# TensorE multiplies ones by ones at the start of ten stages of a four-layer decoder

## The chip, the cores and the metric

The kernel runs on one core of a Trainium2 chip, as one program with one launch. The metric is the device time of an execution in microseconds, the median over several. Times, clocks and rows are those of the profiler on that core.

## What is computed

The input x is [8, 256, 128] in float32, with a context of [8, 64, 128] and three masks. Twelve blocks follow each other, each a pre-norm residual step:

```python
x = x + L0_attn(_layernorm(x), ...)      # 16 heads of 8, softplus queries and keys
x = x + L0_xattn(_layernorm(x), ctx_1024, ...)
x = x + L0_ffn(_layernorm(x), ...)
x = x + L1_attn(_layernorm(x), ...)      # a scan over time
x = x + L1_xattn(_layernorm(x), ctx_1024, ...)
x = x + L1_ffn(_layernorm(x), ...)
x = x + L2_attn(_layernorm(x), ...)      # 16 heads of 64, 4 of keys
x = x + L2_xattn(_layernorm(x), ctx_1024, ...)
x = x + L2_ffn(_layernorm(x), ...)       # attention over the chosen half of the rows
x = x + L3_attn(_layernorm(x), ...)      # 16 heads of 8, causal, rotary
x = x + L3_xattn(_layernorm(x), ctx_1024, ...)
x = x + L3_ffn(_layernorm(x), ...)       # eight experts, one for each row
```

`_layernorm` takes mean and variance of each row of 128 and has no weights. So every block begins with the same step: the rows of x are normalised, then turned (128 rows by 128 features) by TensorE, then multiplied by the first weights.

## The kernel before, in words

x stays in SBUF all the time as 16 tiles of 128 rows. Each block of the model is a stage: it allocates its own SBUF and PSUM tiles and semaphores, opens one block with a program for each engine, and ends with a barrier of all engines (`Stage.close`, L68). Names of tiles start with the stage: l0a, l0x, l0f, l1a, l1x, l1f, l2a, l2xs, temp, l2x, l2f, l3a, l3x, l3f. The model's L2_xattn runs as three of these: l2xs takes statistics of the scores, temp makes a temperature for each head, l2x attends. Weights are fetched in three groups ahead of the stages that use them, and a stage waits for them on its semaphore `loaded`.

Within a stage the batches (8, of 256 rows) are taken singly, in pairs ("lanes") or four at a time. Order on an engine is the order of the program text. Engines meet in semaphores alone, and TensorE writes PSUM banks that VectorE or ScalarE empty.

The start of a stage, the same everywhere (class `Norm`, L149):
- VectorE takes moments of the first rows (`take_moments`, L177: lines 183, 187, 189), GpSimd raises variance plus epsilon to the power -1/2 (`pool`, L204), VectorE normalises the rows (`norm_rows`, L195), for one to four batches in turn.
- GpSimd also clears tiles that need it (the values' tiles in the attention stages).
- TensorE waits for `loaded`, then for the normalised rows (`Norm.wait`, L206), and turns them: L971 in the narrow attention (`rows_turned`), L384 in the wide one, L1445 in the cross attention, L2306 in l1a, L2528 in l2f, L2841 in l3x, L3291 in l3f.
- ScalarE copies the turned rows to SBUF, and TensorE multiplies them by the first weights: L980, L393, L1450, L2312, L2534, L2850, L3296.

Three starts differ. In the cross attention (`cross_attention`, L1656, run as l1x, l2xs and l2x) TensorE first makes the keys kT of all batches from the context (L1693), which ScalarE copies (L1705); it then waits for that copy before the loop. In l3x (L3076) the context is normalised first and turned at L3123, and the rows of x are normalised twice. In the narrow attention (`narrow_attention`, L708, run as l0a and l3a) GpSimd clears ten tiles between the first variance and VectorE's first rows, and the score products that follow (L943) use 32 rows of TensorE's 128.

A float32 product is two instructions (passes) in the trace, so a count of x8 is four products of the program. A bf16 product is one.

`onesb` is a tile of ones, [128, 128] in bf16, set once before the first stage (L4446).

Of the kernel before, what the change touches and what calls it, by code (L numbers as in the profile page):

```python
# [148 lines left out]
class Norm:  # L149
# [55 lines left out]

    def wait(self, eng, i):  # L206
        eng.wait_ge(self.xn_done, QT * i + QT)


class SelfLane:  # L210
# [497 lines left out]
def narrow_attention(nc, g, name, wts, spec):  # L708
# [51 lines left out]
    second = [st.ps(f"second{i}") for i in range(W)]  # L760
# [62 lines left out]
    with nc.Block(f"{name}_block") as block:  # L823
# [94 lines left out]

        @block.tensor
        def _(pe):  # L920
            pe.wait_ge(loaded, 16)
            pe.wait_ge(set_up, SETUP)

# [332 lines left out]
def self_attention(nc, g, name, wts, spec):  # L1256
    if spec["d"] == 8:
        narrow_attention(nc, g, name, wts, spec)
        return

    LANES = 2
    nk, rope = spec["kchunks"], spec["rope"]
    st = Stage(nc, name)
    w, loaded = wts.of, wts.loaded
    spread = spec["d"] == 8
    wo = st.sb("wo", [128, 4 * D]) if spread else w("o")
    wo_clear, wo_in = st.sem("wo_clear"), st.sem("wo_in")
    ktab = st.sb("ktab", [128, nk, S])
    turned = st.sb("turned", [128, nk, S])
    phase = st.sb("phase", [128, 4, nk])  # L1270
    tables, step = st.sem("tables"), st.sem("step")

    lanes = [SelfLane(st, n, LANES, g, w, wo, ktab, spec) for n in range(LANES)]

    with nc.Block(f"{name}_block") as block:
        @block.sync
        def _(sp):
            for ln in lanes:
                ln.sync_setup(sp)
            if spread:  # L1280
                o0 = wts.at["o"][0]
                sp.wait_ge(wo_clear, 1)
                for gr in range(4):
                    for j in range(4):
                        r = 32 * gr + 8 * j
                        sp.dma_start(wo[32 * j:32 * j + 8, gr * D:gr * D + D], wts.dram[r:r + 8, o0:o0 + D])\
                            .then_inc(wo_in, 16)

        @block.gpsimd
        def _(pool):  # L1290
            if spread:
                pool.memset(wo[:, :], 0.0).then_inc(wo_clear, 1)
            for ln in lanes:
                ln.pool_setup(pool)
            pool.wait_ge(loaded, 16)
            for ln in lanes:
                ln.nrm.pool(pool, 0)
            batches(pool, [(ln.pool_start, ln.pool_items, ln.STEPS) for ln in lanes])

        @block.tensor  # L1300
        def _(pe):
            pe.wait_ge(loaded, 16)
            if spread:
                pe.wait_ge(wo_in, 256)
            batches(pe, [(ln.tensor_start, ln.tensor_items, ln.STEPS) for ln in lanes])

        @block.scalar
        def _(act):
            if not rope:

                act.wait_ge(tables, 1)
                act.activation(phase[:, 1, :], phase[:, 0, :], ACT.Sin).then_inc(tables, 1)
                act.activation(phase[:, 2, :], phase[:, 0, :], ACT.Sin, scale=0.5).then_inc(tables, 1)
            batches(act, [(ln.scalar_start, ln.scalar_items, ln.STEPS) for ln in lanes])

        @block.vector
        def _(v):
            v.wait_ge(loaded, 16)
            if not rope:


                v.tensor_scalar(phase[:, 3, :], w("bias"), 0.0, -2 * np.pi, ALU.min, ALU.max).then_inc(step, 1)
                v.wait_ge(step, 1)
                v.tensor_scalar(phase[:, 3, :], phase[:, 3, :], np.pi, 3.1415925, ALU.add, ALU.min)\
                    .then_inc(step, 1)
                v.wait_ge(step, 2)
                v.tensor_scalar(phase[:, 0, :], phase[:, 3, :], -3.1415925, None, ALU.max).then_inc(tables, 1)
                v.wait_ge(tables, 3)
                v.tensor_tensor(phase[:, 3, :], phase[:, 2, :], phase[:, 2, :], ALU.mult).then_inc(step, 1)
                v.wait_ge(step, 3)  # L1330
                v.tensor_scalar(phase[:, 2, :], phase[:, 3, :], 2.0, -1.0, ALU.mult, ALU.add).then_inc(step, 1)
                v.wait_ge(step, 4)
                for c in range(nk):
                    v.tensor_scalar(turned[:, c, :], w("turn"), phase[:, 1, c:c + 1], None, ALU.mult)\
                        .then_inc(step, 1)
                for c in range(nk):
                    v.wait_ge(step, 5 + c)
                    v.scalar_tensor_tensor(ktab[:, c, :], w("cos"), phase[:, 2, c:c + 1], turned[:, c, :],
                                           ALU.mult, ALU.subtract).then_inc(tables, 1)
                v.wait_ge(tables, 3 + nk)  # L1340
            for ln in lanes:
                v.wait_ge(ln.v_set, 1)
                ln.nrm.take_moments(v, 0)
            for ln in lanes:
                ln.nrm.norm_rows(v, 0)
            batches(v, [(ln.vector_start, ln.vector_items, ln.STEPS) for ln in lanes])
    st.close()
# [308 lines left out]
def cross_attention(nc, g, name, wts, mode):  # L1656
# [16 lines left out]
    with nc.Block(f"{name}_block") as block:  # L1673
        @block.sync
        def _(sp):
            for ln in lanes:
                ln.sync_setup(sp)

        @block.gpsimd
        def _(pool):  # L1680
            for ln in lanes:
                ln.pool_setup(pool)
            for ln in lanes:
                ln.nrm.pool(pool, 0)
            pool.wait_ge(kT_done, 1)
            with pool.Fori(0, B // LANES) as i:
                in_turn(*(ln.pool(pool, i) for ln in lanes))

        @block.tensor
        def _(pe):  # L1690
            pe.wait_ge(loaded, 16)

            pe.matmul(kps[:, :], w("k"), g["ctxT"][:, :, :], start=True, stop=True).then_inc(kT_filled, 1)  # L1693
            pe.wait_ge(kT_done, 1)
            if mode == "stats":
                pe.wait_ge(w1s_done, 3)
            with pe.Fori(0, B // LANES) as i:
                in_turn(*(ln.tensor(pe, i) for ln in lanes))

        @block.scalar  # L1700
        def _(act):
            act.wait_ge(loaded, 16)
            act.activation(qbias[:, :], w("qb"), ACT.Copy, scale=SCALE).then_inc(set_up, 1)
            act.wait_ge(kT_filled, 1)
            act.activation(kT[:, :, :], kps[:, :].rearrange("p (b k) -> p b k", b=B), ACT.Identity, bias=w("kb"))\  # L1705
                .then_inc(kT_done, 1)
            act.wait_ge(set_up, 1)
            with act.Fori(0, B // LANES) as i:
                in_turn(*(ln.scalar(act, i) for ln in lanes))

        @block.vector
        def _(v):
            v.wait_ge(loaded, 16)
            if mode == "stats":

                for f, n in enumerate((SC * S, S, (SC - 1) * S)):
                    v.tensor_scalar(w1s[:, f * 64:f * 64 + 64], w("w1")[:, f * 64:f * 64 + 64], 1.0 / n, None,
                                    ALU.mult).then_inc(w1s_done, 1)
            for ln in lanes:
                v.wait_ge(ln.v_set, 1)  # L1720
                ln.nrm.take_moments(v, 0)
            for ln in lanes:
                ln.nrm.norm_rows(v, 0)

            v.wait_ge(kT_done, 1)
            if mode == "stats":
                v.tensor_reduce(ksum[:, :], kT[:, :, :], AX.X, ALU.add).then_inc(ksum_done, 1)
                v.wait_ge(ksum_done, 1)
            with v.Fori(0, B // LANES) as i:
                in_turn(*(ln.vector(v, i) for ln in lanes))  # L1730
# [502 lines left out]
def L1_attn(nc, g, wts):  # L2233
# [24 lines left out]
    lanes = [Lane(st, n, HB) for n in range(HB)]  # L2258
# [19 lines left out]
    with nc.Block("l1a_block") as block:  # L2278
# [16 lines left out]

        @block.tensor
        def _(pe):
            pe.wait_ge(loaded, 16)

            def turn(hf):  # L2300
# [401 lines left out]
def L2_ffn(nc, g, wts):  # L2702
# [7 lines left out]
    with nc.Block("l2f_block") as block:  # L2710
        @block.sync
        def _(sp):
            for ln in lanes:
                ln.T.credit(sp)

                sp.sem_inc(ln.sub_done, ln.SR)
# [11 lines left out]

        @block.tensor
        def _(pe):  # L2730
            pe.wait_ge(loaded, 16)
            with pe.Fori(0, B // LANES) as i:
                in_turn(*(ln.tensor(pe, i) for ln in lanes))
# [342 lines left out]
def L3_xattn(nc, g, wts):  # L3076
# [18 lines left out]
    with nc.Block("l3x_block") as block:  # L3095
# [21 lines left out]

        @block.tensor
        def _(pe):
            pe.wait_ge(loaded, 16)  # L3120
            pe.wait_ge(cstep, 2 * CT + 2)
            for t in range(CT):
# [46 lines left out]
def L3_ffn(nc, g, wts):  # L3169
# [45 lines left out]
    rps = st.ps("rps")  # L3215
# [16 lines left out]
    with nc.Block(f"{name}_block") as block:  # L3232
# [48 lines left out]

        @block.tensor
        def _(pe):
            pe.wait_ge(loaded, 16)
            with pe.Fori(0, B // LANES) as b:
                for ln in range(LANES):
# [1228 lines left out]
```

## Time and profile before

| | |
|---|---|
| median of 3 runs | 2538.42 us (2532.01 to 2539.28) |
| the profiled execution | 2532.22 us |
| its span, first to last instruction | 2530.4 us |
| mean granted clock of TensorE | 0.885 of full |
| TensorE busy (matmuls) | 1982.7 us, 78% |
| VectorE busy | 1640.1 us, 65% |
| ScalarE busy | 1062.9 us, 42% |
| GpSimd busy | 943.5 us, 37% |

Rows name PE (TensorE's matmuls), PEld (its weight loads), DVE (VectorE), ACT (ScalarE), POOL (GpSimd). A row of the timeline has the start in us from the span's start, the time from the first start to the last end of a merged group, engine, line and operation, output and inputs by the names of the program, shapes and count, and in brackets the idle time before it with what ended it. A row of a windows view has a stretch, its length, the busy time of each engine in it with the number of instructions, the mean granted clock of TensorE (1.00 is 2.4 GHz, 0.50 is 1.2 GHz), and the DMA traffic.

### The profile page before, as it was taken

To read this page: it belongs to the slowest core of one execution; us is meant where nothing else is said; L and a number is where in the kernel's file an instruction comes from. 1 tells how busy PE (TensorE), PEld (TensorE's weight loads), DVE (VectorE), ACT (ScalarE), POOL (GpSimd) and SP (SyncE) were. 2 spreads that over 40 slices of the span, in tenths; PEclk is the share of its full clock that TensorE was granted. 3 is DMA by queue.
4 is the path that set the end of the run, shared out by engine and by line. 5 is a ranking of instruction groups with operands and counts; after the bars stand their busy time and mean duration, and the time that the engine had idled before them with its cause. 6 is when DMAs were issued, how large, how long until landed. Compare 5 with 4: busy or idle time off the path is not lost. (4 is left out here: it accounts for less than half of the span.)

```text
span 2530.4 us, 42115 instructions
## 1 busy us (share of the span) xinstructions
PE 1982.7 (78%) x13174; PEld 1350.3 (53%) x13174; DVE 1640.1 (65%) x4360; ACT 1062.9 (42%) x2667; POOL 943.5 (37%) x1388
## 2 busy tenths in 40 slices
PE   5996589997588538999995476767996999999732
PEld 2554358886564215656652243554664665666532
DVE  5774757776788886666659888766763446464611
ACT  2663445554334224464463433322443545445310
POOL 3550246664301105544444321213663325252422
PEclk7998689999899758999997688887998999999867
DMA  1003311111300000000000000000000000000121
GB/s 37 1 2 153 139 29 20 21 20 15 145 1 0 0 0 1 1 0 0 0 1 0 0 1 0 0 0 1 1 2 5 1 1 0 0 0 0 50 61 54
DMA packets 34066, 48.54 MB, mean 19 GB/s; under 512 B 3488, under 2 KB 29222, under 8 KB 33296
## 3 DMA queue, kind: packets, MB, share of 16 engines
q1 hardware_dynamic: 23872, 38.63, 4.4%
q0 software_dynamic: 7888, 7.22, 1.8%
q8 instruction: 70, 1.15, 0.2%
q10 hardware_dynamic: 2176, 1.05, 0.1%
q14 instruction: 60, 0.49, 0.1%
HBM read 37.95 MB, written 9.01 MB: 19 GB/s over the span
## 5 line engine op out<-in xcount | busy, mean ns | idle before, releaser
L2980 ACT ACTIVATE l3x_lane_p<-l3x_lane_s,l3x_lane_nmax 128x192 f32<-128x192 f32 (+1 forms) x256 | 119.0, 470 | 114.3 <-DVE l3x_lane_nmax L3037 114.3
L337 POOL TENSOR_TENSOR l2a_lane_p<-l2a_lane_p,l2a_lane_weight 128x512 f32<-128x512 f32 (+1 forms) x128 | 105.8, 827 | 110.9 <-DVE l2a_lane_weight L673 107.8
L2826 POOL TENSOR_TENSOR l3x_lane_pc<-l3x_lane_p,l3x_lane_rec 128x128 f32<-128x128 f32 x128 | 51.1, 399 | 256.7 <-DVE l3x_lane_rec L3044 255.3
L573 ACT ACTIVATE l2a_lane_p<-l2a_lane_r,l2a_lane_nmax 128x128 f32<-128x128 f32 (+1 forms) x256 | 106.1, 428 | 45.4 <-DVE l2a_lane_nmax L661 45.3
L435 PE MATMUL l2a_lane_r<-l2a_lane_kbd,l2a_lane_q 128*128 128x256 f32 (+1 forms) x256 | 109.4, 512 | 0.0
L2827 POOL TENSOR_TENSOR l3x_lane_p<-l3x_lane_p,l3x_lane_rec 128x512 f32<-128x512 f32 (+1 forms) x128 | 105.7, 826 | 0.0
L1153 DVE TENSOR_REDUCE l0a_nmax<-l0a_first 128x2 f32<-128x512 f32 x128 | 82.5, 687 | 35.0 <-PE l0a_first L943 33.1
L3037 DVE TENSOR_REDUCE l3x_lane_nmax<-l3x_lane_s 128x2 f32<-128x640 f32 (+1 forms) x128 | 87.9, 687 | 24.9 <-PE l3x_lane_s L2892 24.2
L2886 PE MATMUL l3x_lane_s<-l3x_lane_k,l3x_lane_q 64*128 64x320 f32 (+1 forms) x512 | 89.9, 428 | 8.8 <-ACT l3x_lane_p L2980 8.5
L943 PE MATMUL l0a_first<-l0a_km,l0a_q 32*128 32x512 f32 x256 | 90.5, 704 | 0.8 <-DVE l0a_nmax L1153 0.8
L393 PE MATMUL l2a_lane_r<-l2a_lane_xnT,L_attn_weights 128*128 128x256 f32 x384 | 90.5, 391 | 0.0
L661 DVE TENSOR_REDUCE l2a_lane_nmax<-l2a_lane_r 128x2 f32<-128x512 f32 (+1 forms) x128 | 71.0, 556 | 28.1 <-PE l2a_lane_r L439 24.7
L1089 ACT ACTIVATE l0a_pt<-l0a_second 128x512 f32<-128x512 f32 x128 | 69.5, 595 | 46.0 <-PE l0a_second L963 45.9
L1153 DVE TENSOR_REDUCE l3a_nmax<-l3a_first 128x2 f32<-128x256 f32 (+1 forms) x128 | 65.5, 554 | 35.5 <-PE l3a_first L955 34.0
L963 PE MATMUL l0a_second<-l0a_qv,l0a_ka 32*128 32x256 f32 x512 | 81.4, 411 | 7.3 <-ACT l0a_pt L1089 7.3
L1089 ACT ACTIVATE l3a_pt<-l3a_second 128x384 f32<-128x384 f32 x128 | 55.8, 488 | 62.8 <-PE l3a_second L963 62.8
L3691 POOL TENSOR_TENSOR l0f_zrstd<-l0f_zveps,l0f_half 128x1 f32<-128x1 f32 x39 | 41.9, 1075 | 100.9 <-DVE l0f_zveps L4155 100.9
L393 PEld LDWEIGHTS l2a_lane_r<-l2a_lane_xnT,L_attn_weights 128*128 128x128 f32 x384 | 71.1, 193 | 14.4 <-DVEq L597 4.6
L943 PE MATMUL l3a_first<-l3a_km,l3a_q 32*128 32x256 f32 (+1 forms) x256 | 76.4, 559 | 1.2 <-DVE l3a_nmax L1153 0.8
L2328 PE MATMUL l1a_y<-l1a_diag,l1a_state 128*128 128x128 f32 x512 | 65.7, 284 | 13.6 <-DVE l1a_state L2429 13.5
L3809 PE MATMUL l0f_a<-L_ffn_weights,l0f_turned 128*128 x312 | 75.5, 386 | 0.8 <-ACT l0f_turned L3973 0.8
L2908 PE MATMUL l3x_lane_t<-sb_ident,l3x_lane_p 128*128 128x128 f32 x384 | 68.5, 288 | 5.5 <-POOL l3x_lane_p L2827 5.5
(802 smaller groups left out, 6009.7 us busy)
## 6 DMA issues: line engine op xcount, KB each, us to landing
L_ffn_weights<-L_ffn SPq DMA_DIRECT2D x1, 13435.0 KB, 36.0
l3f_w<-L_ffn_W SPq DMA_DIRECT2D x16, 256.0 KB, 4.2
L_attn_weights<-L_attn SPq DMA_DIRECT2D x1, 2449.0 KB, 11.0
L_xattn_weights<-L_xattn SPq DMA_DIRECT2D x1, 2114.0 KB, 19.7
L_ffn_weights<-L_ffn SPq DMA_DIRECT2D x16, 128.0 KB, 3.8
l0f_rows<-l0f_act SPq DMA_DIRECT2D x1, 1056.0 KB, 6.3
l0f_rowv<-L_ffn SPq DMA_DIRECT2D x1, 1024.0 KB, 4.8
l0f_acc<-sb_x SPq DMA_DIRECT2D x1, 1024.0 KB, 5.4
```

What stands on the lines that cost most here:

```text
L337: pool.tensor_tensor(P[:, :, 0:n], P[:, :, 0:n], by[:, i % self.PR, :].unsqueeze(2).to_broadcast([128, 2, n]), ALU.mult).then_inc(self.p_d ...
L393: mm = pe.matmul(R.bank(k)[:, r * S:(r + 1) * S], w(key + "r" * r)[:, c * 128:c * 128 + 128], xnT[:, :], start=True, stop=True)
L435: mm = pe.matmul(so, self.q_sb[:, u * self.nq // self.NP, qt * 128:qt * 128 + 128], self.kbd[:, kh:kh + 2, 0:n], start=True, stop=not self ...
L573: e = act.activation(self.P[m][:, hh, 0:n], R.bank(k)[:, hh * S:hh * S + n], ACT.Exp, bias=self.nmax[:, m, hh:hh + 1], accum_out=self.sums ...
L943: mm = pe.matmul(so, q_sb[n // 2 % 2][32 * t:32 * t + 32, chunk(n % 2), 128 * qt:128 * qt + 128], km[n // 2 % 2][32 * t:32 * t + 32, :, n ...
L963: return pe.matmul(second[i % W][:, c0:c1], ka[m // 2 % 2][32 * t:32 * t + 32, v, m % 2, 128 * kt:128 * kt + 128], qv[m % 2][32 * t:32 * t ...
L1089: act.activation(PT[G % 4][:, t, 0:c1], second[i % W][:, 0:c1], ACT.Exp).then_inc(exped, 1)
L1153: v.tensor_reduce(nmax[n % 2][:, qt, r:r + 17:16], first[i % W][:, :].rearrange("p (v k) -> p v k", v=2)[:, :, 0:k], AX.X, ALU.max, negate ...
L2827: pool.tensor_tensor(P[:, :, SC:n], P[:, :, SC:n], by.to_broadcast([128, 2, n - SC]), ALU.mult).then_inc(self.p_done, 1)
L2886: pe.matmul(self.scores[:, j * 512:j * 512 + n], self.q_sb[lo:lo + 64, u, qt * 128:qt * 128 + 128], self.k_sb[lo:lo + 64, u, 0:n], start=T ...
L2980: e = act.activation(self.P[m][:, hh, 0:n], self.scores[:, hh * 512:hh * 512 + n], ACT.Exp, bias=self.nmax[:, m, hh:hh + 1], accum_out=sel ...
L3037: v.tensor_reduce(self.nmax[:, i % self.PR, :], self.scores[:, :].rearrange("p (j k) -> p j k", j=2)[:, :, 0:n], AX.X, ALU.max, negate=Tru ...
```

## The change

A function `awake` issues n matmuls of ones by ones (stationary 128 by 128, moving 512 columns read from the same tile four times) into one given PSUM bank, each as a product of its own (`start` and `stop`), with no semaphore. It is called at the start of TensorE's program, before any wait, at six places: narrow attention (12), wide attention (8), l1a (8), l2f (8), l3x (12), l3f (10). At the seventh, the cross attention, it comes after the kT product and before the wait for kT's copy (8). As the narrow attention runs in two stages and the cross attention in three, that is ten stages and 94 matmuls. The bank is one that the stage uses later, and the first real product into it starts anew, so no value of the output depends on what the ones leave.

```diff
--- before.py
+++ after.py
@@ -205,6 +205,12 @@
 
     def wait(self, eng, i):
         eng.wait_ge(self.xn_done, QT * i + QT)
+
+
+def awake(pe, g, bank, n):
+
+    for _ in range(n):
+        pe.matmul(bank, g["onesb"][:, :], g["onesb"][:, :].unsqueeze(1).to_broadcast([128, 4, 128]), start=True, stop=True)
 
 
 class SelfLane:
@@ -918,6 +924,7 @@
 
         @block.tensor
         def _(pe):
+            awake(pe, g, second[0][:, :], 12)
             pe.wait_ge(loaded, 16)
             pe.wait_ge(set_up, SETUP)
 
@@ -1299,6 +1306,7 @@
 
         @block.tensor
         def _(pe):
+            awake(pe, g, lanes[0].T.bank(0)[:, :], 8)
             pe.wait_ge(loaded, 16)
             if spread:
                 pe.wait_ge(wo_in, 256)
@@ -1691,6 +1699,7 @@
             pe.wait_ge(loaded, 16)
 
             pe.matmul(kps[:, :], w("k"), g["ctxT"][:, :, :], start=True, stop=True).then_inc(kT_filled, 1)
+            awake(pe, g, lanes[1].scores[0][:, :], 8)
             pe.wait_ge(kT_done, 1)
             if mode == "stats":
                 pe.wait_ge(w1s_done, 3)
@@ -2295,6 +2304,7 @@
 
         @block.tensor
         def _(pe):
+            awake(pe, g, yps[0][:, :], 8)
             pe.wait_ge(loaded, 16)
 
             def turn(hf):
@@ -2728,6 +2738,7 @@
 
         @block.tensor
         def _(pe):
+            awake(pe, g, lanes[0].scores[0][:, :], 8)
             pe.wait_ge(loaded, 16)
             with pe.Fori(0, B // LANES) as i:
                 in_turn(*(ln.tensor(pe, i) for ln in lanes))
@@ -3117,6 +3128,7 @@
 
         @block.tensor
         def _(pe):
+            awake(pe, g, lanes[1].scores[:, 0:512], 12)
             pe.wait_ge(loaded, 16)
             pe.wait_ge(cstep, 2 * CT + 2)
             for t in range(CT):
@@ -3281,6 +3293,7 @@
 
         @block.tensor
         def _(pe):
+            awake(pe, g, rps[:, :], 10)
             pe.wait_ge(loaded, 16)
             with pe.Fori(0, B // LANES) as b:
                 for ln in range(LANES):
```

## Rows read from the trace of the kernel before

**Rows 1.** Page, parts 1 and 2: busy us, and the clock in 40 slices.

```profile
PE 1982.7 (78%) x13174; PEld 1350.3 (53%) x13174; DVE 1640.1 (65%) x4360; ACT 1062.9 (42%) x2667; POOL 943.5 (37%) x1388
...
PEclk7998689999899758999997688887998999999867
```

**Rows 2.** Windows: us; PE, PEld, DVE, ACT, POOL busy (count), clock, DMA, GB/s.

```profile
740.40:743.07 2.67, 0.00 (x0) 0.00 (x1) 1.27 (x2) 0.00 (x0) 0.01 (x1) 1.00 0.00 0
956.99:960.40 3.41, 3.41 (x10) 2.69 (x9) 0.76 (x2) 0.38 (x1) 0.63 (x1) 0.50 0.00 0
38.90:62.70 23.80, 23.04 (x59) 10.41 (x56) 14.20 (x29) 4.60 (x10) 11.87 (x18) 0.50 0.00 1
```

**Rows 3.** Timeline, PE: bf16 products of 512 columns in stage l1f.

```profile
933.57 0.63 PE L2032 MATMUL l1f_lane_ups<-l1f_wq,l1f_lane_xqT 128*128 128x512 bf16 x1
934.00 0.63 PE L2032 MATMUL l1f_lane_gps<-l1f_wq,l1f_lane_xqT 128*128 128x512 bf16 x1
```

**Rows 4.** Windows as rows 2: six stages, block start to first matmul.

```profile
643.44:648.04 4.60, 0.00 (x0) 0.03 (x1) 4.12 (x25) 1.50 (x2) 3.43 (x14) 0.50 1.04 443
952.23:955.62 3.39, 0.00 (x1) 0.03 (x1) 2.27 (x12) 0.00 (x0) 2.46 (x6) 0.70 0.00 0
1564.38:1567.85 3.47, 0.00 (x1) 0.01 (x1) 2.21 (x12) 0.00 (x0) 2.65 (x6) 0.50 0.00 0
1743.35:1749.82 6.47, 0.00 (x0) 0.03 (x1) 5.92 (x16) 0.00 (x0) 5.21 (x12) 0.50 0.07 11
1935.97:1942.91 6.94, 0.00 (x0) 0.03 (x1) 2.54 (x13) 0.00 (x0) 3.27 (x8) 0.55 0.13 40
2389.28:2394.95 5.67, 0.00 (x0) 0.01 (x1) 4.73 (x23) 0.00 (x0) 4.85 (x9) 0.61 0.36 114
```

**Rows 5.** Windows as rows 2: first work of l1x and l2xs.

```profile
746.24:752.23 5.99, 5.82 (x16) 3.77 (x16) 4.07 (x12) 1.72 (x4) 3.21 (x3) 0.50 0.00 0
1325.35:1332.50 7.15, 5.68 (x11) 2.38 (x12) 6.07 (x23) 2.58 (x6) 4.08 (x8) 0.52 0.00 0
```

**Rows 6.** Timeline, PE: first matmuls of stage l0a.

```profile
23.03 0.66 PE L971 MATMUL l0a_mixed<-sb_ident,l0a_xn 128*128 128x128 f32 x2 [12.47 <-POOL l0a_v L844]
```

**Rows 7.** Timeline, PE: transposes of l3a's first and second batch.

```profile
1749.82 0.66 PE L971 MATMUL l3a_mixed<-sb_ident,l3a_xn 128*128 128x128 f32 x2 [8.56 <-POOL l3a_v L844]
...
1756.48 0.44 PE L971 MATMUL l3a_mixed<-sb_ident,l3a_xn 128*128 128x128 f32 x2 [0.82 <-DVE l3a_xn L195]
```

**Rows 8.** Windows as rows 2: projections L980 of these two batches.

```profile
1751.02:1754.80 3.78, 3.78 (x9) 3.06 (x10) 0.76 (x2) 0.00 (x0) 0.60 (x1) 0.50 0.00 0
1757.39:1759.40 2.01, 1.99 (x8) 1.44 (x8) 1.90 (x10) 0.00 (x0) 0.13 (x1) 1.00 0.04 8
```

**Rows 9.** Timeline, PE: first work of stages l1a and l3x.

```profile
649.98 3.48 PE L2312 MATMUL l1a_lane_ps<-l1a_u,L_attn_weights 128*128 128x256 f32 x8
...
1942.91 1.09 PE L3123 MATMUL l3x_lane_s<-sb_ident,l3x_raw 128*128 128x128 f32 x4 [8.98 <-DVE l3x_raw L3152]
```

**Rows 10.** Timeline, PE: kT products, first transposes of l1x, l2xs, l2x.

```profile
743.10 1.10 PE L1693 MATMUL l1x_lane_s<-sb_ctxT,L_xattn_weights 128*128 128x512 f32 x2 [2.75 <-PEq L46]
746.24 0.68 PE L1445 MATMUL l1x_lane_t<-sb_ident,l1x_lane_xn 128*128 128x128 f32 x2 [2.05 <-DVE l1x_lane_xn L195]
...
1328.43 0.68 PE L1445 MATMUL l2xs_lane_t<-sb_ident,l2xs_lane_xn 128*128 128x128 f32 x2 [1.30 <-DVE l2xs_lane_xn L195]
...
1457.82 2.05 PE L1693 MATMUL l2x_lane_s<-sb_ctxT,L_xattn_weights 128*128 128x512 f32 x2 [2.06 <-PEq L72]
1460.95 0.68 PE L1445 MATMUL l2x_lane_t<-sb_ident,l2x_lane_xn 128*128 128x128 f32 x2 [1.09 <-DVE l2x_lane_xn L195]
```

**Rows 11.** Timeline, DVE: waits for PE at the start of l1x, l2x, l3f.

```profile
752.43 0.69 DVE L1608 TENSOR_REDUCE l1x_lane_top<-l1x_lane_s 128x8 f32<-128x512 f32 x1 [1.47 <-PE l1x_lane_s L1473]
...
1466.27 0.69 DVE L1608 TENSOR_REDUCE l2x_lane_top<-l2x_lane_s 128x8 f32<-128x512 f32 x1 [0.59 <-PE l2x_lane_s L1469]
...
2397.91 0.17 DVE L3387 TENSOR_SCALAR l3f_logit<-l3f_x 128x16 f32 x1 [0.75 <-PE l3f_x L3296]
```

## The prediction

> **What bounds the kernel now.** I read the page first, for the engines and the clock: TensorE is busy for 78% of the span and VectorE for 65%, and the granted clock stands at 9 tenths or more in 21 of the 40 slices and lower in the other 19 [rows 1]. No engine bounds the whole program; it is a string of stages with barriers between. So I went to the start of each stage that the change touches, and asked three things there: how long TensorE is idle, at which clock its first work then runs, and who waits for that work.
>
> The windows from block start to first real matmul show TensorE with nothing to do for 3.39 to 6.94 us while VectorE and GpSimd normalise, and a clock at 0.50 (1.2 GHz) or on its way there [rows 4]. The work that follows runs at 0.50: in l1x TensorE is busy for 5.82 of 5.99 us at that level [rows 5]. The price of the lower level is seen in one pair of windows: eight projection passes take 3.78 us at 0.50 and 1.99 us at 1.00 [rows 8]; a pair of transposes takes 0.66 against 0.44 us [rows 7]. The clock comes back only after dense work: in l2a ten passes fill 3.41 us and all of them run at 0.50 [rows 2]. And it does not fall at once: over 2.67 us without a matmul before l1x it stays at 1.00 [rows 2]. That is the opening for the change: spend the idle time on a burst, and find the clock full when the rows arrive.
>
> **The change, step by step.** It removes and moves nothing. It adds 94 matmuls: at seven places, passed ten times (the narrow attention runs as l0a and l3a with 12 each, the cross attention as l1x, l2xs and l2x with 8 each, l1a, l2a and l2f 8 each, l3x 12, l3f 10). No semaphore is added, no DMA, no instruction on another engine. What is queued behind a burst is its own stage's first transpose, and behind that ScalarE's copy of the turned rows.
>
> One matmul of the burst is a bf16 product of 512 columns. Two such, back to back at the lower clock, start 0.43 us apart [rows 3]. So 8 take 3.4 us, 10 take 4.3 and 12 take 5.1, less where the clock rises on the way. Against the idle times of rows 4: l1a 4.60 us for 3.4; l2a 3.39 for 3.4, but its clock is 0.70 there, so less; l2f 3.47 for 3.4; l3a 6.47 for 5.1; l3x 6.94 for 5.1; l3f 5.67 for 4.3. All fit, so these bursts cost nothing; their cover is the normalisation, and without it they would cost those same 3.4 to 5.1 us each. In the cross attention the burst stands behind the kT product. In l1x this takes 1.10 us, at the full clock, and the transposes start 3.14 us after it starts [rows 10]; 8 matmuls at half of 0.43 take 1.7 us, and fit. In l2x it takes 2.05 us, at the lower clock; its two passes keep TensorE for about 1.7 us, and with 3.4 us of burst the transposes come up to 2 us late. l2xs is much the same.
>
> What each stage gains if the clock is full when its first real rows arrive:
> - **l1a**: eight passes, 3.48 us [rows 9], by the ratio of rows 8: 1.8, and 0.2 for transposes: 2.0.
> - **l2a**: ten passes of the dense run, 3.41 us at 0.50 [rows 2]: 1.7, and 0.2: 1.9. TensorE is the bound there.
> - **l3a**: 1.8 from rows 8, 0.2 from rows 7: 2.0.
> - **l1x**: VectorE waits 1.47 us for the first scores [rows 11]. A wait at full clock still remains, estimated at 0.3: 1.2.
> - **l2x**: a wait of 0.59 us [rows 11] and two smaller behind it, 0.9 in all, less what the late transposes take back: 0.3.
> - **l2xs**: 0. VectorE is busy for 6.07 of 7.15 us and is the bound [rows 5].
> - **l3f**: 0.75 us of waiting for the logits [rows 11], four times; half of it goes: 1.3.
> - **l2f** 0.6 and **l3x** 0.4, by the same halves (four transposes take 1.09 us in l3x [rows 9]).
> - **l0a**: 0. The burst ends some 5 us before the first rows at 23.03 us [rows 6], and by then the clock is down again.
>
> Sum with every burst a success: 9.7 us. But a burst is short. The dense run of l2a needed 3.4 us of work until the clock rose [rows 2], and a burst of 8 is just 3.4 us; where the clock was in l3a, 3.78 us of passes ended before it rose [rows 8]. The unknown cost is thus how many bursts find their rise in time. The ends are 0 of 9.7 and all of it. I take 0.6: the bursts of 12 and 10 are longer than what l2a needed, those of 8 are a toss. Gain: 5.8 us. Little is late behind it, since the stages end in barriers.
>
> One rule would cut the sum. Transposes run at both paces here, 0.66 and 0.44 us for the same pair [rows 7]. The Trainium skill (TensorE: Matmul & The Clock Gate, Part 4: PE-mode transpose) says that the full clock does not engage for transposes; by it their shares, 1.2 of the 9.7 us, would go and the gain be 5.1 us. The rows disagree, and I keep 5.8.
>
> **Against which time.** The profiled execution took 2532.2 us with a span of 2530.4, which is 6.2 below the median of the three runs shown (2532.0 to 2539.3); its durations give a gain, not a level. Off its own time this is 2526.4; off the median, 2538.4 less 5.8, 2532.5. About 0.3% (7.6 us) is what a measurement of this kernel can tell from no change, so this forecast lies within it.
>
> **Rivals.**
> 1. Forecast: some of the bursts land, 3 to 7.6 us gained, 2532.5 us. Chance 0.45.
> 2. Nearly all land. For: the counts are close to the idle times and the clock stays up through 2.67 us of idling [rows 2]. Against: the toss above. 9.7 us, 2528.7. Chance 0.28.
> 3. The full clock, once there, also carries over the first batches of l0a and l3a. In l0a TensorE is busy for 23.04 of 23.80 us at 0.50 [rows 2]; VectorE's 14.20 us bound what could be had, 9.6 us. With the forecast's 5.8 that is 2523.0. Against: this stretch of 32-row products is 97% busy and stays at 0.50 all the same, so a burst ahead of it will not hold. Chance 0.07.
> 4. Nothing: the clock falls again before the first real rows, or rises too late, and the change doesn't do what it says. 2538.4 us. The burst and the idle time after it are of one size. The same page of the Trainium skill (Part 1) calls the number of slow matmuls at a start run-variable and the whole ramp under 1% of a typical span; by it not much over 25 us is at stake at all, in a kernel that passes ten starts. Chance 0.12.
> 5. Slower: the bursts outlast their cover. This decides when one matmul of the burst costs over about 0.6 us in place of 0.43. At 0.6, 8 take 4.8 us: l1a, l2a, l2f, l3a, l3x and l3f are then late by 0.2, 1.4, 1.3, 0.7, 0.3 and 0.3, and the three cross attentions, behind kT, by 2.6, 3.4 and 3.4: 13.6 us, less the 5.8, is 7.8 slower, 2546.2. A price of that kind would come from weight loads that don't hide, or from the one bank written over and over. Against: rows 3, the same shape at 0.43. Chance 0.08.
>
> **The numbers.** Likeliest is case 1: 2532.5 us. The range reaches down past case 2 and over part of case 3, as the runs shown differ by 7 us among themselves, and up to case 4 with that spread: 2524 to 2540. Faster by over 0.3%: cases 2 and 3, 0.35. Within 0.3%: cases 1 and 4, 0.57. Slower: 0.08.
>
> **What would show it.** Right: ten bursts of 0.43 or 0.21 us per matmul; granted clock 1.00 over the first projections of l3a (8 passes in 2.0 us) and l2a; l1x's first wait of VectorE down from 1.47 us; mean clock slightly over 0.885; l0a unchanged. The burst of l2x ends after 1460.95 us in its stage's terms, and its transposes are late by 1 to 2 us. Wrong: a clock of 0.50 over those projections (case 4), l0a's long stretch at 1.00 (case 3), or burst matmuls 0.6 us apart with the first transposes late in most stages (case 5).

## The result, and the profile after

The changed kernel takes 2554.86 us (median of 11 runs, 2542.15 to 2557.96), the kernel before on the same chip 2539.28 us (11 runs, 2531.75 to 2544.45). The ratio is 1.0058, with a 95% interval of 1.0041 to 1.0076: slower by some 15 us. The profiled execution took 2550.94 us with a span of 2549.1 (before 2532.2 and 2530.4).

From the page of the kernel after, parts 1 to 3, the lines that answer to [rows 1], and the queue that brings instructions:

```profile
PE 2019.7 (79%) x13264; PEld 1364.0 (54%) x13268; DVE 1640.4 (64%) x4360; ACT 1062.6 (42%) x2667; POOL 944.0 (37%) x1388
...
PEclk7997689998899659999996698888998999999967
...
q8 instruction: 98, 1.61, 0.3%
```

From the page of the kernel before, part 3, the same queue:

```profile
q8 instruction: 70, 1.15, 0.2%
```

The busy time of the other engines differs by 0.5 us at most. TensorE is busy for 37 us more, which is about what the bursts take: 94 matmuls at 0.2 to 0.43 us are 19 to 40 us. The clock is no better (mean 0.882, before 0.885). The last line is the odd one: 94 more matmuls with 94 more weight loads, 188 instructions (four of the matmuls have no record in the trace), came with 28 more packets of 16 KB.

Next, stage lengths, from the first to the last instruction that writes a stage's tiles. All but one stage differ by under 2 us: l0a +0.9, l0f -0.8, l1a -0.2, l1x +1.9, l2a -0.8, l2xs +0.3, l2x +0.8, l2f -0.7, l3a -1.3, l3f +0.8, the others by 0.2 or less. The exception is l3x: 450.8 us before, 467.8 after. **The whole loss is there**, and it isn't at the burst. l3x is a loop of four rounds. The timeline of PE shows the passage from the first round to the second; before:

```profile
2060.79 1.28 PE L2924 MATMUL l3x_lane_t<-L_xattn_weights,l3x_lane_ot 128*128 128x128 f32 x10
2061.91 0.60 PE L2841 MATMUL l3x_lane_t<-sb_ident,l3x_lane_again_xn 128*128 128x128 f32 x4
2062.94 7.17 PE L2850 MATMUL l3x_lane_t<-l3x_lane_xnT,L_xattn_weights 128*128 128x256 f32 x32 [0.44 <-ACT l3x_lane_xnT L2948]
```

and after:

```profile
2054.27 7.41 PE L2935 MATMUL l3x_lane_t<-L_xattn_weights,l3x_lane_ot 128*128 128x128 f32 x64
2064.20 0.65 PE L2852 MATMUL l3x_lane_t<-sb_ident,l3x_lane_again_xn 128*128 128x128 f32 x4 [2.51 <-issue]
2065.28 1.22 PE L2861 MATMUL l3x_lane_t<-l3x_lane_xnT,L_xattn_weights 128*128 128x256 f32 x2 [0.44 <-ACT l3x_lane_xnT L2959]
2066.89 9.06 PE L2861 MATMUL l3x_lane_t<-l3x_lane_xnT,L_xattn_weights 128*128 128x256 f32 x30 [0.39 <-issue]
```

Before, the last products of a round and the first transposes of the next follow without a gap. After, TensorE sits idle for 2.51 us and the releaser is "issue": it waited for nothing that the profile shows, no semaphore and no data. Then 32 projection passes take 10.3 us (1.22 and 9.06) in place of 7.17, with another 0.39 us of unnamed idle time among them. In the trace's own records, TensorE's backward branch at this point takes 4.31 us (3.97 and 4.24 at the next two) where before it takes 0.21 or 0.22. The next rounds start 114.1 and 113.7 us apart in place of 108.2 and 108.2. The windows (columns as in [rows 2]) of the first passes of round two, before:

```profile
2061.90:2066.30 4.40, 3.96 (x22) 3.34 (x21) 1.21 (x4) 2.68 (x5) 0.00 (x0) 1.00 0.00 0
```

and after, with the same of round four:

```profile
2064.20:2073.30 9.10, 8.27 (x25) 6.43 (x26) 0.00 (x0) 3.41 (x6) 0.00 (x0) 0.62 0.01 2
...
2292.00:2301.00 9.00, 7.13 (x21) 5.57 (x22) 0.00 (x0) 2.81 (x5) 0.00 (x0) 0.62 0.01 2
```

Behind the branch into round three the clock is 0.80 over 8.7 us. So one long branch costs twice: TensorE stands still, and then finds its granted clock at 0.62 to 0.80 where it was 1.00. Followed on VectorE's instructions, counted from the stage's first write, the three back edges cost 6.2, 5.2 and 6.9 us, 18.3 in all; round one had been 1.3 us shorter, which leaves the 17.0. The DMA share, the last column but one, isn't zero either. The DMA view of the window from 2059 to 2389 us, that is rounds two to four, says for the kernel before "DMA packets 0"; for the kernel after it says:

```profile
DMA packets 27, 0.44 MB, mean 1 GB/s; under 512 B 0, under 2 KB 0, under 8 KB 0
...
q8 instruction: 27, 0.44, 0.5%
```

Nine packets a round. Before, TensorE's code for the loop is fetched in round one and then stays; after, it is fetched anew in every round. Others feel it as waits of a new size. In the view of waits over l3x, after:

```profile
POOL l3x_lane_pc L2837 <- DVE l3x_lane_rec L3055: 272.6, 88, 48.0
...
DVE l3x_lane_k L3022 <- PE l3x_lane_t L2870: 69.8, 32, 14.1
```

Before, the same two waits were, with the line numbers of that kernel:

```profile
POOL l3x_lane_pc L2826 <- DVE l3x_lane_rec L3044: 255.3, 88, 41.1
...
DVE l3x_lane_k L3011 <- PE l3x_lane_t L2859: 52.5, 32, 10.4
```

The counts are the same, 88 and 32. Each sum is 17.3 us longer, close to the stage's loss of 17.0.

### The profile page after: what moved, and what is told of

It is laid out like the page before. It is cut to its first block and busy times, and to the rows that moved or that the text cites. A ratio compares the mean times of both kernels' runs of the same rounds, so it can differ in the third digit from the quotient of the medians.

```text
span 2549.1 us, 42299 instructions
## 1 busy us (share of the span) xinstructions
PE 2019.7 (79%) x13264; PEld 1364.0 (54%) x13268; DVE 1640.4 (64%) x4360; ACT 1062.6 (42%) x2667; POOL 944.0 (37%) x1388
## 3 DMA queue, kind: packets, MB, share of 16 engines
q8 instruction: 98, 1.61, 0.3%
## 5 line engine op out<-in xcount | busy, mean ns | idle before, releaser
L2338 PEld LDWEIGHTS l1a_y<-l1a_diag,l1a_state 128*128 128x128 f32 x512 | 63.3, 202 | 19.0 <-issue 19.0
```

What stands on the lines that cost most here:

```text
L2338: mm = pe.matmul(y_of(HB * hf + bb, t), state[i % SB][:, bb, t * 128:t * 128 + 128], diag[:, n, :], start=False, stop=True, skip_group_che ...
```

## The experiments

**Theory A.** The bursts aren't at fault, the place of the code is. The change puts 84 matmuls with 84 weight loads, 168 instructions, ahead of l3x's loop in TensorE's program. The trace has records of 1564 instructions from one branch to the next; the workings here and in the expectations take 1566. At 16 KB a packet, and 256 instructions in one as the runs below suggest, a body of that size lies in seven packets or, from 29 of 256 starting places (27 by 1564), in eight. The theory says: seven stay loaded between rounds, eight don't. **Rival:** the bursts do it, through the clock or the bank. The tool for telling them apart is a matmul with next to no work, issued where TensorE waits anyway ahead of l0a:

```python
def padded(pe, g, bank, n):
    for _ in range(n):
        pe.matmul(bank[0:32, 0:16], g["onesb"][:, 0:32], g["onesb"][:, 0:16], start=True, stop=True)

        @block.tensor
        def _(pe):
            if name == "l0a":
                padded(pe, g, second[0], N)
```

The first four ran together, beside 30 runs of the kernel before (median 2540.48 us).

**The place without the bursts.** Edit: the kernel before with N = 84.

> The kernel before with 84 tiny matmuls (16 columns, 168 instructions) in l0a's idle start, as many instructions as the bursts put ahead of l3x's loop, and no burst anywhere. Theory A (place of the code): the loop of l3x sits where the change put it, its three backward branches take about 4 us each instead of 0.21, each round's first projections run at clock 0.50, and the stage is about 16 us longer: +14 to +18 us. Theory B (the bursts themselves, their clock or their time in l3x): no branch over 0.3 us and the time of before within 3 us.

Measured: 2552.13 us (7 runs), ratio 1.0045 [1.0024, 1.0067]; l3x 467.3 us, 16.5 longer than before; branches of 3.77, 3.98 and 4.00 us; 98 packets. Its PE timeline at the three passages begins with

```profile
2067.15 0.65 PE L2849 MATMUL l3x_lane_t<-sb_ident,l3x_lane_again_xn 128*128 128x128 f32 x4 [1.97 <-issue]
...
2180.45 0.65 PE L2849 MATMUL l3x_lane_t<-sb_ident,l3x_lane_again_xn 128*128 128x128 f32 x4 [2.19 <-issue]
...
2295.15 0.65 PE L2849 MATMUL l3x_lane_t<-sb_ident,l3x_lane_again_xn 128*128 128x128 f32 x4 [2.21 <-issue]
```

No burst is in this kernel, and the idle time of unnamed cause is there. The rival falls.

**The bursts at another place.** Edit: the changed kernel with N = 44, so 256 instructions in all.

> The changed kernel with 44 tiny matmuls (88 instructions) in l0a's idle start, so that l3x's loop is 256 instructions (16 KB, one instruction fetch) behind its place in the kernel before. Theory A: branches of 0.21 us, no refetch in l3x's later rounds, l3x back to about 451 us; time of before less 0 to 6 us. Theory B: still about 15 us slower than before.

Measured: 2534.09 us (12 runs), ratio 0.9981 [0.9967, 0.9996]; l3x 449.4 us, no long branch, 71 packets. Its second round begins without idle time:

```profile
2063.68 0.60 PE L2860 MATMUL l3x_lane_t<-sb_ident,l3x_lane_again_xn 128*128 128x128 f32 x4
```

All ten bursts are in, and the kernel is faster than before by 0.2%.

**Another place still.** Edit: the changed kernel with N = 16 (200 instructions).

> The changed kernel with 16 tiny matmuls (32 instructions) more in l0a. The loop body is 1566 instructions; if it must touch no more than seven 256-instruction pieces, then only some 30 of 256 places for its start are bad and 32 instructions more leave them. Theory A in this narrow form: branches of 0.21 us and the time of before less 0 to 6 us. If it is not so narrow (or theory B): 4 us branches and +15 us stay.

Measured: 2535.89 us (12 runs), ratio 0.9984 [0.9970, 0.9998]; l3x 449.5 us, 71 packets.

**Without l3x's own burst.** Edit, 144 instructions remaining:

```diff
-            awake(pe, g, lanes[1].scores[:, 0:512], 12)
```

> The changed kernel without the twelve matmuls in l3x alone (24 instructions less ahead of its loop). Theory B: the 17 us of l3x vanish, as their cause is gone. Theory A: they vanish only if the 24 instructions cross the edge of the bad places; branches of 4 us or of 0.21 us tell which, and the time goes with them (+15 us or about that of before).

Measured: 2534.91 us (12 runs), ratio 0.9975 [0.9964, 0.9987]; l3x 449.7 us, 71 packets. Read alone, this run would have pointed at l3x's burst as the culprit. With the two before it, it shows a place: 0, 144, 200 and 256 are good, 168 is bad. It also hints that l3x's burst is worth little: the stage is 1.1 us shorter than before without it and 1.4 with it. That is one pair of profiles; among kernels with the burst and a good place the stage takes 449.1 to 450.8 us, so its worth isn't settled.

Theory A says more than "some places are bad": it gives a period and a width. The next three runs, one execution each, test both.

**One period on.** Edit: the kernel before with N = 212 (424 instructions, 168 plus 256).

> The kernel before with 212 tiny matmuls ahead of l0a and no burst: 424 instructions more ahead of l3x's loop, which is the 168 of the change plus 256, one packet of the instruction queue. Theory A (what counts is where the loop's 1566 instructions lie against packets of 256 instructions; they fit seven packets but not eight): the same place within a packet as after, so the three backward branches of l3x take about 4 us again, l3x is 16 to 17 us longer than before (about 467), and the instruction queue has about 98 packets plus one or two. Rival (it is the length of the program ahead of the loop, or an unlucky single address, that does it): l3x stays at 451, or changes by another amount.

Measured: 2553.97 us; l3x 467.7 us, 99 packets, branches of 4.04, 4.25 and 3.54 us. The period holds.

**The width, lower end.** Edit: the kernel before with N = 77.

> The kernel before with 77 tiny matmuls ahead of l0a and no burst: 154 instructions more. By theory A a loop of 1566 instructions needs an eighth packet from 29 of the 256 places it can start at (7 times 256 is 1792, less 1566 is 226). Those 29 places hold 168 and don't hold 144 or 200, so they hold at least one of 154 and 182, and both only if they begin at exactly 154: of this run and the one at 182, one has l3x at about 467 us and the other at 451. Rival (the bad places are a wide stretch, or alignment to something smaller such as a cache line): both slow or both as before.

Measured: 2534.74 us; l3x 450.7 us, 70 packets, branches as before. In its waits the row of VectorE for the keys is the old one:

```profile
DVE l3x_lane_k L3019 <- PE l3x_lane_t L2867: 52.5, 32, 10.4
```

**The width, upper end.** Edit: the kernel before with N = 91.

> The kernel before with 91 tiny matmuls ahead of l0a: 182 instructions more, the other end of the test of theory A. Exactly one of this run and the one at 154 has the long branches (l3x about 467 us, 98 packets of instructions), the other has l3x at 451 and about 70 packets. Rival: both slow or both as before.

Measured: 2561.67 us; l3x 473.9 us, 98 packets, branches of 3.88, 3.40 and 3.85 us. The same row:

```profile
DVE l3x_lane_k L3019 <- PE l3x_lane_t L2867: 75.6, 32, 15.2
```

Exactly one of the two is slow, as the width of 29 asks. That width isn't measured: 168 and 182 are bad, 154 and 200 are good, so the bad stretch is 15 to 45 places wide. The size of the loss was not as expected: l3x is 23 us longer here, not 17. The timeline shows that TensorE is caught twice at each back edge, once before the first transpose of the round and once behind it:

```profile
2070.11 0.32 PE L2849 MATMUL l3x_lane_t<-sb_ident,l3x_lane_again_xn 128*128 128x128 f32 x1 [2.09 <-issue]
2072.87 0.90 PE L2849 MATMUL l3x_lane_t<-sb_ident,l3x_lane_again_xn 128*128 128x128 f32 x3 [2.43 <-issue]
```

The other two back edges look the same (1.61 and 2.70 us, 2.06 and 2.71 us). The kernel after the change also stops a second time in each round, but later and for less (0.39, 0.95 and 1.42 us, among the projections). What sets where the second stop falls wasn't tried.

**Only the stages that seemed to gain.** This ran with the three above; ratios are to 17 runs of the kernel before (median 2538.32 us). Edit to the changed kernel:

```diff
-            awake(pe, g, second[0][:, :], 12)
+            if name == "l3a":
+                awake(pe, g, second[0][:, :], 12)
...
-            awake(pe, g, lanes[1].scores[0][:, :], 8)
...
-            awake(pe, g, yps[0][:, :], 8)
...
-            awake(pe, g, rps[:, :], 10)
```

> The changed kernel with bursts only in l2a, l2f, l3a and l3x (8, 8, 12, 12), so 80 instructions ahead of l3x's loop. Theory A with the stage terms as measured (l2a 0.7, l2f 0.6, l3a 1.2, l3x 1.2 us gained; l2x 0.8, l2xs 0.3 and l3f 0.8 us lost to their bursts): no long branch, those three at their lengths of before, from l2a to the end 3.8 us shorter than before and 1.7 shorter than with all bursts; median ratio about 0.997 to 0.998. Rival (the early bursts of l0a, l1a and l1x carry the median's gain, through a better clock in the long stages): ratio 0.999 to 1.000, worse than the runs with all bursts and a good place (0.998).

Measured: 2536.73 us (12 runs), ratio 0.9993 [0.9974, 1.0012]. The median missed the expectation of 0.997 to 0.998. It lies where the rival put it (0.999 to 1.000, the early bursts carry the gain), but the interval holds both. l2xs and l2x are back at 125.3 and 104.1 us and l3a and l3x keep their gain, but l3f stays 0.9 longer without its burst, and l2a and l2f gained only 0.1. The PE timeline shows why in l2a:

```profile
952.67 2.41 PE L213 MATMUL l2a_lane_t<-sb_onesb 128*128 128x512 bf16 x8 [2.17 <-PEq L46]
956.02 0.66 PE L390 MATMUL l2a_lane_r<-sb_ident,l2a_lane_xn 128*128 128x128 f32 x2 [0.94 <-issue]
956.90 0.69 PE L390 MATMUL l2a_lane_r<-sb_ident,l2a_lane_xn 128*128 128x128 f32 x2 [0.23 <-DVE l2a_lane_xn L195]
```

The burst took 2.41 us (granted clock 0.75 over it) and was over sooner; the transposes behind it ran at the lower level (0.66 us a pair). The same burst in the second run with all bursts at 256 (below) took 3.57 us and left the second pair at 0.50 us. A burst that meets a full clock is the shorter one, and may be wasted.

The last four ran together, each with 256 instructions ahead of l3x, beside 35 runs of the kernel before (median 2538.00 us).

**No burst, 256 instructions.** Edit: the kernel before with N = 128.

> The kernel before with 128 tiny matmuls ahead of l0a and no burst: 256 instructions more, a whole packet, so that every later loop lies as before. Theory A (place within a packet is all that the extra instructions matter for): ratio 1.000, within 0.9985 to 1.0015, no long branch, l3x 451 us. Rival (extra instructions cost or help in themselves, and the 0.998 of the runs with bursts is theirs): a ratio off 1 by 0.002.

Measured: 2535.09 us (12 runs), ratio 0.9995 [0.9976, 1.0013]; l3x 451.1 us, 71 packets. The tiny matmuls cost and bring nothing that can be told, within 0.2%.

**All bursts at 256 again.** Edit: as the earlier one with N = 44.

> The changed kernel with 44 tiny matmuls more, the same as the earlier run at 256, a second time, beside the same place without bursts. Theory B (the bursts are worth what their stages show, l2a 0.7, l2f 0.6, l3a 1.2, l3x 1.2 less 1.9 in l2xs, l2x and l3f: some 2 us): ratio 0.999, and l2a to l3f again 2 us shorter than before. Rival B2 (they are worth the 5 to 6 us of the medians, the rest through l0a, l0f and l1x): ratio 0.9975 to 0.998 again.

Measured: 2531.56 us (12 runs), ratio 0.9981 [0.9964, 0.9998]. The ratio of the earlier run comes again. Its profile shows only 1.0 us less from l2a to the end, with l2a 3.5 us shorter and l3f 2.7 longer. The median speaks for rival B2 and the stages for theory B; one profiled execution of a kernel is too few to settle by which stages the median falls.

**Without l0a's burst.** Edit: l0a's burst left out as above, N = 56.

> The changed kernel without l0a's burst, with tiny matmuls that keep 256 instructions. Forecast's term (l0a's burst is worth 0, since it ends 5 us before the first rows): the same as the run with all bursts, within 0.001, and l0a's own length scatters between 212 and 223 us from execution to execution with and without it. Rival (the burst moves the clock of l0a's long stretch, for better or worse): more than 0.0015 between the two.

Measured: 2535.74 us (12 runs), ratio 0.9994 [0.9979, 1.0008]. It differs by 0.0013 from all bursts, and the intervals overlap: unclear. l0a takes 222.8 us here. Over the 14 profiles it takes 214.7 to 222.6 us with its burst (six of them) and 211.8 to 222.8 without (eight), so a single length says nothing.

**Without the cross attention's bursts.** Edit, with N = 68:

```diff
-            awake(pe, g, lanes[1].scores[0][:, :], 8)
```

> The changed kernel without the three bursts of the cross attention, same place. Theory B: those cost 1.1 us together in l2xs and l2x and up to 2 in l1x, since the transposes come late behind them; without them l2xs and l2x are at their lengths of before (125.3 and 104.1 us), and the ratio is lower by 0.0005 to 0.001 than with all bursts. Rival (the forecast's term: l1x gains 1.2 us and l2x 0.3): higher by 0.0005.

Measured: 2532.19 us (12 runs), ratio 0.9978 [0.9960, 0.9996]; l2xs 125.1 and l2x 104.1 us. Against the other runs with bursts there, l2x comes back from 104.9 us as expected; against the last run with all bursts (125.1 and 103.6) neither is shorter. The median moves by 0.0003, less than its interval, so neither side of the expectation is settled by it.

Stage lengths of all profiles, in us ("rest" is from the first write of l2a to the last of l3f, less l3x):

```
ahead of l3x   bursts        l0a    l1x    l2a    l2x    l2f    l3a    l3x    l3f    rest
  0            none        214.8  110.1  370.7  104.1  176.9  190.6  450.8  127.5  1113.7
168            all         215.7  111.9  369.9  104.9  176.2  189.3  467.8  128.3  1112.9
168            none        215.1  111.0  370.7  104.1  176.9  190.6  467.3  127.8  1114.1
256            all         221.2  110.1  370.0  104.9  176.2  189.4  449.4  128.3  1113.1
200            all         222.6  110.1  370.0  104.9  176.3  189.4  449.5  128.4  1113.3
144            not l3x     216.2  113.7  370.0  104.9  176.3  189.4  449.7  128.7  1113.5
424            none        216.2  113.5  371.0  104.1  176.9  190.6  467.7  127.7  1114.2
154            none        211.8  111.3  370.6  104.1  176.9  190.6  450.7  130.2  1116.4
182            none        222.7  110.1  370.6  104.1  176.9  190.6  473.9  127.9  1114.1
 80            four        214.3  111.3  370.6  104.1  176.8  189.3  449.6  128.4  1113.2
256            none        221.2  113.2  370.3  104.1  176.9  190.6  451.1  130.1  1115.9
256            all         214.7  110.2  367.2  103.6  176.3  191.5  450.8  130.2  1112.8
256            not l0a     222.8  110.0  370.7  104.9  176.2  189.4  449.4  128.4  1113.7
256            not cross   221.1  112.7  367.1  104.1  176.2  190.7  449.1  128.3  1110.1
```

The l3x column falls into two groups with nothing between: 449.1 to 451.1 us at 0, 80, 144, 154, 200 and 256; 467.3 to 473.9 at 168, 182 and 424. Bursts are in both groups.

## Why the prediction was wrong, step by step

**The step that failed** is the first sentence of "The change, step by step": "It removes and moves nothing." The change moves every instruction of TensorE behind it. That was costed at nothing because each added instruction has a cover of its own where it stands; what it does to the place of a later loop was not asked. The place alone (the kernel before with 84 tiny matmuls) cost 16.5 us of l3x in the profile and 11.7 us in the median, a ratio of 1.0045, against a forecast gain of 5.8 us. No rival held it. Rival 5 had the sign, but its mechanism didn't happen. By the medians the bad place costs more with the bursts (1.0058 against 0.9981, some 20 us) than without (1.0045 against 0.9995, some 13 us); the intervals overlap, and whether the bursts add to it stays open.

**The price of a burst matmul** held: 0.43 us at the lower clock [rows 3]. Eight take 3.57 us in l1a, twelve 5.28 in l3a. In the timelines after, the first work of l1a and of l3a:

```profile
644.50 3.57 PE L213 MATMUL l1a_y<-sb_onesb 128*128 128x512 bf16 x8 [19.42 <-PEq L4477]
649.07 1.89 PE L2316 MATMUL l1a_lane_ps<-sb_ident,l1a_lane_xn 128*128 128x128 f32 x8 [1.00 <-DVE l1a_lane_xn L195]
650.80 1.90 PE L2322 MATMUL l1a_lane_ps<-l1a_u,L_attn_weights 128*128 128x256 f32 x8
```

```profile
1745.55 5.28 PE L213 MATMUL l3a_second<-sb_onesb 128*128 128x512 bf16 x12 [2.12 <-PEq L46]
1751.99 0.41 PE L978 MATMUL l3a_mixed<-sb_ident,l3a_xn 128*128 128x128 f32 x2 [1.16 <-POOL l3a_v L850]
1752.94 1.99 PE L987 MATMUL l3a_mixed<-l3a_xnT,L_attn_weights 128*128 128x256 f32 x8 [0.54 <-ACT l3a_xnT L1062]
...
1757.56 3.58 PE L987 MATMUL l3a_mixed<-l3a_xnT,L_attn_weights 128*128 128x256 f32 x8 [0.47 <-ACT l3a_xnT L1062]
```

**The bursts land**: l1a's eight passes fall from 3.48 us [rows 9] to 1.90, l3a's from 3.78 [rows 8] to 1.99, the pair of transposes from 0.66 [rows 7] to 0.41, all as in the prediction. **But most stages don't get shorter by as much.** Two reasons, both visible. The clock also falls at other times than before. In l3a the second batch pays half of it back: its passes took 2.01 us in rows 8 and take 3.58 now. The full clock came earlier and also went earlier: VectorE's instructions lie 2.0 us earlier in the stage than before ahead of these passes, and 1.0 behind them. The stage is 1.3 us shorter, not 2.0. The other reason is in l1a: TensorE wasn't what the end waited for. On VectorE's timeline the scan that sets the pace starts here:

```profile
658.05 4.75 DVE L2439 TENSOR_TENSOR_SCAN l1a_state<-l1a_du,l1a_decay 128x1028 f32<-128x1028 f32 x2 [1.37 <-ACT l1a_decay L2381]
```

Before, it started at 657.38. The whole stage lies 1.03 us later in this trace (the first transposes at 649.07 against 648.04), so of the 1.6 us won on TensorE 0.4 reaches the scan, and the stage ends with 0.2. The term was 2.0.

**l1x** did what was foreseen at its start. VectorE's first wait for scores was 1.47 us [rows 11]:

```profile
752.00 0.69 DVE L1616 TENSOR_REDUCE l1x_lane_top<-l1x_lane_s 128x8 f32<-128x512 f32 x1 [0.23 <-PE l1x_lane_s L1481]
```

Followed on VectorE's instructions, the stage runs 1.4 us ahead of before (the term was 1.2) until 52 us into it, and loses that later. Its length scatters between 110.0 and 113.7 us, with bursts and without, so the 1.2 us can't be found in one profile's length.

**l2x** was put at 0.3 gained; it lost 0.8 in five of six profiles with its burst. The transposes start 4.83 us after kT, against 3.13 in [rows 10], so they are 1.7 late, inside the "up to 2" of the prediction:

```profile
1459.87 2.05 PE L1701 MATMUL l2x_lane_s<-sb_ctxT,L_xattn_weights 128*128 128x512 f32 x2 [2.06 <-PEq L72]
1461.71 3.15 PE L213 MATMUL l2x_lane_s<-sb_onesb 128*128 128x512 bf16 x8
1464.70 0.60 PE L1453 MATMUL l2x_lane_t<-sb_ident,l2x_lane_xn 128*128 128x128 f32 x4
```

The delay was seen and priced too low. Without the burst l2x is at 104.1 us again.

**l3f** was put at 1.3 (0.75 us four times, halved, is 1.5: a slip in the sum) and gained nothing. Its burst met the full clock and was over in 2.32 us; 3.32 us of idle time followed:

```profile
2407.19 2.32 PE L213 MATMUL l3f_rps<-sb_onesb 128*128 128x512 bf16 x10 [2.54 <-PEq L46]
2412.83 1.12 PE L3304 MATMUL l3f_x<-sb_ident,l3f_lane_xn 128*128 128x128 f32 x4 [3.32 <-DVE l3f_lane_xn L195]
```

The windows over these first rows give a clock of 0.53 after and 0.50 before, and the wait for the logits is 0.75 us as in rows 11. This is rival 4, in one stage.

**l2f** (0.6 forecast, 0.7 measured) and **l3x's transposes** (four took 1.09 us in [rows 9] and take 0.63) are as foreseen; the first transposes of l3x's loop come after 7.07 us of idle time and take 0.68 us a pair with and without the burst, so it doesn't reach them. **l2a** (1.9) gave 0.8 here and from 0.1 to 3.6 in the seven other profiles with its burst. The two profiles with 0.1 are those where the burst was short (2.41 and 2.35 us); in the other six it took 3.57 us and the gain was 0.7 or more. VectorE's instructions show the rest. The long burst puts the stage 1.8 us ahead, as the term said, and 3.5 us ahead from the middle on. Then, some 310 us into the stage, 2.8 us go in one place, where the granted clock falls after the change and not before:

```profile
1260.00:1270.00 10.00, 8.91 (x43) 5.09 (x42) 8.23 (x28) 6.54 (x31) 3.71 (x5) 1.00 0.00 1
...
1260.00:1270.00 10.00, 9.14 (x29) 5.10 (x30) 6.30 (x22) 4.98 (x24) 2.27 (x3) 0.69 0.01 2
```

The first line is from before, the second from after. In the last run with all bursts the same window is at 1.00, and the 3.5 us stay, so whether the clock falls there isn't settled by the burst alone. The prediction weighed only the clock at the start of a stage, and where it falls later on weighs more.

**l0a** shows nothing that can be told from its scatter. Its long stretch isn't carried, so rival 3 falls: the window from 40 to 60 us has a clock of 0.64 here, but 0.50 in the runs at 200 and 256, and 0.68 in the run with four stages, which has no burst in l0a.

**The sum of the gains** was 5.8 us. With the loop at a good place, all bursts gave 0.9981, 0.9984 and 0.9981 of 2540.48 or 2538.00 us: 4.8, 4.1 and 4.8 us, with intervals from 0.5 to 9. The size was about right by luck, as its terms were not: the later stages show only 1 to 2 us of it, and the stages whose clock falls differently from one execution to the next scatter by more than the rest.

**The two rules.** The four transposes of l3x at 0.63 us in place of 1.09 say again that transposes profit from the full clock, against Part 4 of the page that the prediction cites (Trainium skill, TensorE: Matmul & The Clock Gate). Whether transposes alone would raise the clock, no run here shows. With its Part 1, which calls the number of slow matmuls at a start run-variable, the traces agree: from 40 to 60 us the granted clock is 0.50 before and 0.68 in the run with four stages, with the same TensorE program up to there.

## What to carry to other kernels

An instruction that is free where it stands can still cost at the far end of the program, since it shifts every loop behind it. When a small edit changes a stage that it doesn't touch, look for idle time with the releaser "issue" at a loop's back edge and compare the packets of the instruction queue; then shift the code by a few empty instructions and measure again before judging the edit. If seven packets are kept and eight aren't, a body of up to 1537 instructions is safe at any place, and one from there to 1792 is at risk at the more places the longer it is. That is an estimate from the one body tried here. The shift is a knob of its own: tune it last.

Time won on an engine at the start of a stage is not the stage's gain. Ask what the stage's pace is set by, and whether a clock that rises sooner also falls sooner, there or far behind in the stage.

## What the runs showed of the hardware

- TensorE's code arrives in packets of 16 KB. 256 instructions more make one packet more (70 and 71 without a long branch, 98 and 99 with one). A loop body of some 1565 instructions is kept from round to round at six starting places and fetched anew, nine packets a round, at three; the places 168 and 424, 256 apart, behave alike, and so do 0 and 256; 154 and 182 differ.
- A backward branch takes 0.21 or 0.22 us where the body is kept and 3.4 to 4.3 us where it isn't. With the lower clock after it a round is 5.5 to 5.7 us longer on average; the worst place cost 7.7 us a round (23.1 by three).
- That seven packets are kept and eight are not is the reading that gave the period and the width before they were measured. How the chip holds them, and why nine packets come in a round and not eight, was not looked into.
- The same burst of eight at the same point of l2a, behind the same 2.17 us of idle time, took 2.41 us in one run and 3.57 in another.
- Behind the same burst the granted clock fell some 310 us into l2a in one profile (0.69 over 10 us) and stayed at 1.00 in another; the fall cost 2.8 us.
